# Order of the down projection and the turning of the next rows in a mixture-of-experts loop

**Profile.** The page is one execution under the profiler, slowest core; times in us unless marked ns, Lnnn a source line. Parts: engine busy times, 40 slices in busy tenths (PEclk is TensorE's granted clock), DMA queues, the critical chain, the costliest instruction groups (busy, mean ns, idle before and its releaser), DMA issues. The chain is left out here.

```text
span 2398.4 us, 100564 instructions
## 1 busy us (share of the span) xinstructions
PE 2056.0 (86%) x42291; PEld 1375.7 (57%) x42306; DVE 1364.9 (57%) x3517; ACT 791.8 (33%) x1695; POOL 857.6 (36%) x1109
## 2 busy tenths in 40 slices
PE   3998888899579999999999999666648988889896
PEld 2544444444257777777777777443436565556564
DVE  3455555654646666666666666454535655655553
ACT  1232232232212222222222222111135565555553
POOL 0000000000143323333333333355546766766764
PEclk9899999999789999999999999777679999999998
DMA  6000000001021111111111111222369998999996
GB/s 250 18 1 0 0 0 0 0 0 53 1 36 21 23 25 20 25 24 21 25 23 21 25 22 22 56 47 38 47 173 223 238 237 224 234 239 220 235 224 115
DMA packets 98402, 192.08 MB, mean 80 GB/s; under 512 B 16315, under 2 KB 43987, under 8 KB 98363
## 3 DMA queue, kind: packets, MB, share of 16 engines
q1 hardware_dynamic: 63003, 116.18, 20.3%
q0 software_dynamic: 32960, 71.98, 14.5%
q10 hardware_dynamic: 2400, 3.42, 0.4%
HBM read 127.45 MB, written 43.71 MB: 71 GB/s over the span
## 5 line engine op out<-in xcount | busy, mean ns | idle before, releaser
L843 PE MATMUL bank<-whi,hx 128*8 128x128 bf16 (+1 forms) x20480 | 482.7, 222 | 10.0 <-issue 5.9
L843 PEld LDWEIGHTS bank<-whi,hx 128*8 128x8 bf16 (+1 forms) x20480 | 360.3, 114 | 114.1 <-DVE hx L981 113.5
L843 PE MATMUL bank<-wlo,hx 128*8 128x128 bf16 (+1 forms) x12288 | 308.6, 219 | 0.0
L1471 POOL DMA_INDIRECT out_rows<-y,slot_tok x128 | 238.6, 1864 | 179.3 <-DMA out_rows<-y,slot_tok 73.9
L1516 PE MATMUL bank<-xgT,wgu_hi 128*112 128x256 bf16 (+1 forms) x1536 | 276.7, 282 | 2.2 <-DVE xgT L1640 2.2
L994 POOL COPY xT<-hx 128x32 f32 x256 | 62.3, 243 | 527.2 <-DVE hx L981 527.2
L822 PE MATMUL bank<-w_in,xc 128*128 (+1 forms) x528 | 231.8, 522 | 5.8 <-ACT gq L901 5.8
L1516 PE MATMUL bank<-xgT,wgu_lo 128*112 128x256 bf16 (+1 forms) x768 | 215.1, 280 | 0.0
L843 PEld LDWEIGHTS bank<-wlo,hx 128*8 128x8 bf16 (+1 forms) x12288 | 213.8, 95 | 0.0
L966 DVE STREAM_TRANSPOSE rT<-bank 128x128 f32<-128x128 f32 x256 | 81.2, 317 | 219.6 <-PE bank L843 219.6
L1516 PEld LDWEIGHTS bank<-xgT,wgu_hi 128*112 128x112 bf16 (+1 forms) x1536 | 180.1, 123 | 38.4 <-issue 31.4
(11 more groups left out here) (258 smaller groups left out, 3912.0 us busy)
## 6 DMA issues: line engine op xcount, KB each, us to landing
wgu<-in_w_gate_up SPq DMA_DIRECT2D x64, 704.0 KB, 4.7
whh<-parts SPq DMA_DIRECT2D x207, 96.0 KB
wdn<-in_w_down SPq DMA_DIRECT2D x64, 224.0 KB, 4.3
wdn<-in_w_down SPq DMA_DIRECT2D x64, 128.0 KB, 5.3
hs_rows<-rows SPq DMA_DIRECT2D x16, 288.0 KB
x<-in_x SPq DMA_DIRECT2D x4, 1024.0 KB, 19.3
out_rows<-x SPq DMA_DIRECT2D x16, 256.0 KB
w_in<-in_W_qkv SPq DMA_DIRECT2D x1, 3072.0 KB, 27.1
```

The source lines that it names most:

```text
L843: last = nc.tensor.matmul(into[32 * j:32 * j + rows, 0:P], hk, part[:, k, at:at + P], start=False, stop=(a + 1 == len(passes) and k == KC ...
L1471: nc.gpsimd.indirect_dma_start(self.out, bass.IndirectOffsetOnAxis(slot_tok[:, u:u + 1].bitcast(U32), 0), y[e % 2][h][:], None, compute_op ...
```

**Old kernel.**

| what | value |
|---|---|
| median of three runs | 2413.53 us (2410.09 to 2419.91) |
| profiled execution, its own time | 2400.13 us |
| span of that execution | 2398.4 us |
| TensorE (PE) busy, share of the span | 2056.0 us, 86% |
| VectorE (DVE), ScalarE (ACT), GpSimd (POOL) busy | 1364.9, 791.8, 857.6 us |
| share of the ending chain: DMA of the scatter-add (`out_rows<-y`) | 12% |
| share of the ending chain: GpSimd issuing it (L1471) | 5% |
| share of the ending chain: DMA of the gather (`xg`) | 2% |
| TensorE, 16 turns of one expert, at full clock, in the chain | 0.89 us |
| TensorE, down product of one half (6 matmuls), at full clock, in the chain | 1.41 us |
| sigmoid (ScalarE, L1572), mean of one | 599 ns |
| silu product (VectorE, L1645), mean of one | 691 ns |
| the two products with up (VectorE, L1653 and L1654), mean of one | 414 and 425 ns |
| cast of the inner values (ScalarE, L1579), mean of one | 608 ns |

**Task.**

```python
g = jnp.einsum('ech,ehi->eci', buf, w_gate)
u = jnp.einsum('ech,ehi->eci', buf, w_up)
y = jnp.einsum('eci,eih->ech', jax.nn.silu(g) * u, w_down)
y_tok = y[flat_e, p] * (topk_w.reshape(-1) * valid)[:, None]
return jnp.zeros((n, H), x.dtype).at[rows].add(y_tok)
```

**Modification.** TensorE's order within a period becomes: gate and up of this expert, down of the last, turns of the next. The copies of the turned rows move back in the order of the two engines that make them. On ScalarE the copy now comes after both weighings and the cast of the inner values; on VectorE it comes after the products, the split of the down weights and the rest of the inner values.

```diff
@@ TensorE
                 def period(t):
                     gate_up(t)
+                    if t.within(-1):
+                        down(t, -1)
                     if t.within(1):
                         turn_x(t, 1)
-                    if t.within(-1):
-                        down(t, -1)
@@ ScalarE
                 def period(t):
                     gate(t)
-                    if t.within(1):
-                        keep_x(t, 1)
                     if t.within(-1):
                         weigh(t, -1, 0)
                     keep_inner(t)
                     if t.within(-1):
                         weigh(t, -1, 1)
+                    if t.within(1):
+                        keep_x(t, 1)
                     if t.within(2):
                         split_gu(t, 2)
```

**Predicted.** Scatter-adds were taken to hold the core at about 9.2 us per expert, TensorE close behind at 8.3 + 1.1 = 9.4, as before; 0.1 us for each of 64 experts added 6 us. Forecast 2420 us, 8 times in 10 between 2396 and 2450.

**After the run.** Change in run time: -0.66%.

The changed kernel takes 2394.41 us, median of 15 runs (2388.57 to 2401.72), against 2410.71 us for the kernel before, also 15 runs (2398.41 to 2419.91). The ratio is 0.9934, 95% interval 0.9917 to 0.9951: faster by two thirds of a per cent, some 16 us.

A forecast was written before the change was run, and what follows sets the result against it.

The forecast's parts named there:

- TensorE's period: TensorE's time per expert: 8.3 us of work plus 1.1 us bare gives 9.4 us, the same as before.
- 8.3 us of work per expert: TensorE's busy share of a 9.4 us expert in the steady stretch, beside 1.06 us idle.
- 1.1 us of bare copy: Before gate and up, TensorE waits for copies of turned rows; about 1.1 us per expert stays uncovered.
- 4.7 less 3.7: ScalarE and VectorE need about 4.7 us until xgT is complete; down and the turns fill 3.7 of it.
- The 0.1 us per expert: Loss added for each of 64 experts, 6 us in all.
- the wait for gathered rows would go: TensorE's wait ahead of the turns, 69.2 us in the stage, is removed; rows get 2.8 us longer to land.
- The fear that nothing would be left to catch up after a half-clock stretch: TensorE's period stays 9.4 us, with nothing left to catch up after a stretch at half clock.
- The chain of adds: Scatter-adds hold the core: 2.24 us issue, 5.86 until landed, three short issue steps, about 9.2 us per expert.
- The other side: y freed of next rows, adds and gathers up to 2.8 us sooner; 0.3 us off each expert's chain gives 2394 us.

The follow-up runs named there:

- the ring of eight: Kernel before with eight gather buffers instead of four, so rows are gathered seven experts ahead, all engines' order as before: 2489.15 us, ratio 1.0338.

**Why the prediction was wrong.**

**The main cause.** The changed kernel is faster because two things that slowed the loop of the kernel before are gone: the stretches in which TensorE ran at half clock, and the adds whose issue was held up by VectorE's long split of the gate and up weights. It took 2394.41 us against 2410.71, a ratio of 0.9934 (0.9917 to 0.9951). Each of the two was taken away with every engine's order left as before. Sixteen filling matmuls in the wait for the gathered rows brought the clock from 0.95 to 1.00 and the ratio to 0.9964 (0.9941 to 0.9987), with the adds' issue as long as ever (1.88 us); 22 gave 0.9942 (0.9914 to 0.9971) on a slower chip. The split done in four pieces shortened an add's issue from 1.87 to 1.67 us and gave 0.9939 (0.9915 to 0.9963), with seven half-clock stretches still in the trace; it also shortened the gathers' issue, and the mean clock rose a little, so not all of that gain is the adds'. The change has both, clock 1.00 and 1.67 us. That the two don't add up in it is argued, not shown: with the split in pieces the median period was 8.67 us (9.09 before), while TensorE's own loop in the change is 9.06 us by its timeline, so that the loop now sets the pace. The stage takes 9.14 us per expert, 9.50 before.

**TensorE's period.** The prediction took 8.3 us of work per expert, added 1.1 us of bare copy and found 9.4 us, the same as before. Its own parts (4.7 less 3.7) give 1.0, and 1.04 was measured: the bare copy was right in size. Its path was not quite the one foreseen: the prediction followed ScalarE's copy, while VectorE's, which stands behind the split of the down weights and the rest of the inner values, ended 68.4 of the 69.5 us of this wait. The 8.3 us was mis-sized, and that step failed. It was TensorE's busy time in a stretch with a granted clock of 0.97, and the prediction held that clock fixed although the change alters the very gaps after which it fell. At clock 1.00 the work is 8.0 us (3.95 for gate and up, 2.99 for down, 1.08 for the turns), and the period 9.06. The 0.1 us per expert that the forecast of 2420 us added had nothing behind it.

**The gaps.** That the wait for gathered rows would go was right (69.2 us to 10.7), and that as much would come back in front of gate and up was right too (69.5 us). What the prediction missed is that equal idle time is not an equal clock. Before, the waits in front of the turns were uneven: at one place 2.08 us without work and 0.40 more were followed by 10 us at a clock of 0.50. After, nearly every gap is the same 1.04 us, and the clock stays at 1.00. The fear that nothing would be left to catch up after a half-clock stretch was idle, since none came in the trace of the change. It describes another kernel: with TensorE's new order alone and the copies in their old place, gathers came 4 us late four times, half-clock periods of 15 to 17 us followed, the loop of 9.01 us could not make them good, and the ratio was 1.0039 (1.0006 to 1.0073). Each of the four was a gather whose issue began inside VectorE's split of gate and up and took 2.1 us instead of 0.97. In the changed kernel, with the copies moved back, the second gather usually begins 0.81 us ahead of the split, and no such stall is left: the change's gain needs the new place of the copies too.

**The chain of adds.** The prediction took a chain of 9.2 us per expert (an add's issue of 2.24 us, 5.86 until it has landed, short steps) as what holds the core, and let the change leave it as it is, since not a byte moves. That step failed too. It also took the 2.24 us for the add of the expert's second half; it is the first half's, and the second half's issue lies inside the 5.86. The 2.24 us held a wait for another engine: that add began 0.88 us into VectorE's 1.62 us split of gate and up. One that began 0.07 us into it took 3.06 us, while the next one, clear of it, took 1.58. The change moves VectorE's and GpSimd's work against each other, so that most adds fall between the splits (the mean issue is 1.67 us instead of 1.87) and the gathers lie under VectorE's other work instead (1.37 us before, 1.55 after) while the adds are landing. The Trainium skill bears on this in "SBUF — State Buffer", section "SBUF: two separate sides": VectorE and GpSimd share one pair of SBUF ports as an exclusive lock, held for a whole instruction, and a VectorE instruction with two SBUF inputs takes it against a GpSimd instruction that reads SBUF. By that rule an add that comes second waits for the split's end; the trace agrees, with 3.06 us for 1.55 of split left and 1.58 alone. The add reads its row numbers from SBUF.

**The other side.** The prediction's case for a faster kernel, y no longer held up by the next expert's rows, named 2394 us, and 2394.41 was measured. Its observation is in the trace: leaving out the longest single wait of each, GpSimd waited 23.3 us for y before (38.7 less 15.4) and 0.3 after (20.2 less 19.9). That the number came true is chance all the same, and as the main cause it fails. Before already, the first y of an expert was ready 3.5 us ahead of its add in the median, and 5.5 after. The old order, with down still behind the turns, gained as much with a split in pieces and part of it with a filled wait. The new order of TensorE alone is no test of it, since ScalarE there still copies the next expert's rows before it weighs y.

**Rivals that fell.** Gathering seven experts ahead took the wait for rows away and made the kernel slower (ratio 1.0338). That the two weight loads must be spread over the period was contradicted: with the split of the down weights moved later in the changed kernel, they were issued 1.8 us apart instead of 4.2, and it took 2384.80 us, ratio 0.9874 (0.9850 to 0.9897).

**What stays open.** The copies in their new place with TensorE's old order were not run, nor the filled wait and the split in pieces together; so how much each part of the change brings, and whether the two removals alone reach its gain, isn't shown. With TensorE's new order alone the issue of a late gather ends some 1.1 us later by its own length, but the stall is 4 us; the rest isn't broken down. A fill of 6 matmuls there left three of the stalls and a ratio of 0.9996 (0.9964 to 1.0027). And with the down weights split later the changed kernel gained more (0.9874), though its profiled stage was only 2.4 us shorter (573.3 against 575.7): where that gain lies, the traces don't show.

**What to carry to other kernels.**

Before you call an engine's work per period fixed, look at the granted clock of the rows that it comes from, and ask whether the change makes its gaps longer, shorter or more even. An issue time on GpSimd that varied between 1.6 and 3 us was here not a cost but a wait: lay VectorE's instructions beside it, and move or cut up those that run under it. Such a cut (four pieces instead of one) was worth about as much here as the whole reordering (0.9939 and 0.9934). A gather whose issue met the split was worse than an add: it came some 4 us late, and half-clock periods of 15 to 17 us followed.

**What the runs showed of the hardware.**

Added work on TensorE made the kernel faster: 1024 matmuls whose results nobody reads, put into its waits, raised the granted clock from 0.95 to 1.00 and took the ratio to 0.9964. The same bytes for each expert went at 227 GB/s in the steady part before, 233 after, and 204 with the ring of eight, where an expert took 9.50, 9.14 and 10.51 us: a DMA share of 0.92 before was not yet its limit, since 0.95 was reached after. GpSimd's issue of an indirect DMA waited out VectorE's split of two SBUF operands when it began inside it: 3.06 us for an add that takes 1.6 alone, 2.42 for a gather that takes 0.97. In the four kernels that put down ahead of the turns beside the change itself, 16 waits of over 2 us stood in front of the turns between 1800 and 2340 us, and all 16 came behind such a gather. The down weights' split, moved behind the copy on VectorE alone, made the changed kernel faster again, to 0.9874.
